# Second expert mixture: down product with tokens stationary, gates applied as broadcast columns, sum kept in token rows

## What was changed

The down product has the hidden activations of 128 tokens as its stationary operand and the expert's weights as its moving one, so that `Y` holds token rows; a chunk takes four products of 128 columns in place of one of 512. The gates, already multiplied by the block's gain in one more small GpSimd step, are read as a broadcast column by VectorE's multiply. GpSimd adds experts 0, 1 and 2 to the residual, VectorE expert 3. Steps `cbc`, `last` and `back` are gone, with the six `keep_clock` matmuls at the last group's `back`.

```diff
-PE_AT = {..., "down": 6.44, "cbc": 12.83, "back": 103.94, "nxT": 110.9, ...
+PE_AT = {..., "down": 6.44, "nxT": 110.9, ...
-ACT_AT = {..., "tanh": -0.24, "cbc": 13.22, "nxT": 109.82, ...
+ACT_AT = {..., "tanh": -0.24, "nxT": 109.82, ...
-    "combine": 28.32, "last": 101.93, "back": 107.18, "a_ln": 107.28, ...
+    "combine": 28.32, "a_ln": 107.28, ...
-POOL_AT = {..., "acc": 31.22, ...
+POOL_AT = {..., "acc": 30.5, ...
-TAIL_FILL = {"back": 6, "nxT": 3, "q": 3, "wo": 14, "f_u": 18}
+TAIL_FILL = {"nxT": 3, "q": 3, "wo": 14, "f_u": 18}
...
# SyncE, step "x"
-                    sp.wait_ge(*m_given_back(("back", i - 2)))
+                    sp.wait_ge(summed, E1 * (i - 2) + 1)
...
# GpSimd
+                elif what == "acc" and i % E1 < E1 - 1:
+                    pool.wait_ge(combine_done, i + 1)
+                    if i > 0:
+                        pool.wait_ge(summed, i)
+                    base = xin[i // E1 % 2] if i % E1 == 0 else xmid
+                    nc.gpsimd.tensor_tensor(xmid[:, :, :], base[:, :, :], yn[i % 2][:, :].rearrange("p (j d) -> p j d", j=TG), ALU.add).then_inc(summed, 1)
-                elif what == "acc" and i % E1 in (1, 2):
-
-                    pool.wait_ge(combine_done, i + 1)
-                    if i > 1:
-                        pool.wait_ge(acc_added, i // E1 * 3 + i % E1 - 1)
-                    nc.gpsimd.tensor_tensor(acc[:, :], acc[:, :], part[:, :], ALU.add).then_inc(acc_added, 1)
...
+                    nc.gpsimd.tensor_scalar(gw[:, :, :], gw[:, :, :], tg[:, 2:3], None, ALU.mult).then_inc(pool_gates, 1)
...
-                    pool.wait_ge(*m_given_back(("back", i)))
+                    pool.wait_ge(summed, E1 * (i + 1))
...
# ScalarE
-                if what == "cbc":
-                    if i >= 2:
-                        act.wait_ge(combine_done, i - 1)
-                    nc.scalar.activation(cbc[i % 2][:, :], bank[:, :], ACT.Copy).then_inc(emptied, 1)
...
# VectorE, step "combine"
-                    dve.wait_ge(*m_given_back(("cbc", i)))
-                    if e == 0 and g > 0:
-                        dve.wait_ge(m_full, m_at["back", g - 1] + 1)
-                    if i > 1:
-                        dve.wait_ge(acc_added, 3 * g + max(e - 1, 0))
-                    dst = acc if e == 0 else part
-                    nc.vector.tensor_tensor(dst[:, :], Y[:, :], cbc[i % 2][:, :], ALU.mult).then_inc(combine_done, 1)
-                elif what == "last":
-
-                    dve.wait_ge(combine_done, E1 * (i + 1))
-                    dve.wait_ge(acc_added, 3 * i + 2)
-                    nc.vector.tensor_tensor(acc[:, :], acc[:, :], part[:, :], ALU.add).then_inc(acc_added, 1)
-                elif what == "back":
-                    if i >= 1:
-                        dve.wait_ge(xr_made, i)
-                    nc.vector.scalar_tensor_tensor(xmid[:, :, :], bank[:, :].rearrange("p (j d) -> p j d", j=TG), tg[:, 2:3],
-                                                   xin[i % 2][:, :, :], ALU.mult, ALU.add).then_inc(emptied, 1)
-                    dve.wait_ge(emptied, earlier + 1)
+                    if e == 0:
+                        dve.wait_ge(gates_done, g + 1)
+                    if i >= 2:
+                        dve.wait_ge(summed, i - 1)
+                    nc.vector.tensor_tensor(yn[i % 2][:, :].rearrange("p (j d) -> p j d", j=TG), Y[:, :].rearrange("p (j d) -> p j d", j=TG),
+                                            gates[g % 2][:, :, e:e + 1].broadcast_to([P, TG, D]), ALU.mult).then_inc(combine_done, 1)
+                    if e == E1 - 1:
+                        dve.wait_ge(combine_done, i + 1)
+                        dve.wait_ge(summed, i)
+                        nc.vector.tensor_tensor(xmid[:, :, :], xmid[:, :, :], yn[i % 2][:, :].rearrange("p (j d) -> p j d", j=TG), ALU.add).then_inc(summed, 1)
                 elif what == "a_ln":
+                    dve.wait_ge(summed, E1 * (i + 1))
...
# TensorE
-                if what in ("back", "nxT", "q") and i == NG - 1:
+                if what in ("nxT", "q") and i == NG - 1:
                     keep_clock(TAIL_FILL[what])
...
-                if what == "cbc":
-
-                    g, e = i // E1, i % E1
-                    pe.wait_ge(gates_done, g + 1)
-                    for j in range(TG):
-                        ins = nc.tensor.transpose(bank[:, j * P:(j + 1) * P], gates[g % 2][:, j, e:e + 1].broadcast_to([P, P]), ident[:, :])
-                    ins.then_inc(m_full, 1)
...
-                    nc.tensor.matmul(Y[:, :], w2_f[:, e, cs], h32[i % 3][:, :], start=(c == 0), stop=(c == FC - 1)).then_inc(down_done, 1)
-                elif what == "back":
-                    pe.wait_ge(acc_added, 3 * (i + 1))
                     for j in range(TG):
-                        ins = nc.tensor.transpose(bank[:, j * P:(j + 1) * P], acc[:, j * P:(j + 1) * P], ident[:, :])
-                    ins.then_inc(m_full, 1)
+                        t = slice(j * P, (j + 1) * P)
+                        ins = nc.tensor.matmul(Y[:, t], h32[i % 3][:, t], w2_f[:, e, cs], start=(c == 0 and j == 0), stop=(c == FC - 1 and j == TG - 1))
+                    ins.then_inc(down_done, 1)
```

More of the change, by code:

```diff
@@ L49 @@
 GROUP = 96.0
-PE_AT = {"xnT": -22.71, "logits": -16.05, "up": -1.24, "down": 6.44, "cbc": 12.83, "back": 103.94, "nxT": 110.9, "q": 111.4, "s": 118.2,
+PE_AT = {"xnT": -22.71, "logits": -16.05, "up": -1.24, "down": 6.44, "nxT": 110.9, "q": 111.4, "s": 118.2,
     "pt": 124.29, "pv": 126.04, "wo": 147.6, "f_xt": 181.33, "f_g": 184.32, "f_u": 184.68, "f_ht": 202.83, "f_dn": 208.18,
     "qs": 115, "rT": 143.5}
-ACT_AT = {"xnT": -21.52, "logits": -8.93, "tanh": -0.24, "cbc": 13.22, "nxT": 109.82, "q": 110.19, "exp": 120.17, "pt": 124.92,
+ACT_AT = {"xnT": -21.52, "logits": -8.93, "tanh": -0.24, "nxT": 109.82, "q": 110.19, "exp": 120.17, "pt": 124.92,
     "f_xt": 184.51, "f_g": 185.55, "f_ht": 202.94, "qs": 116, "rT": 144}
 DVE_AT = {"mix": -37.37, "ln": -30.97, "lnx": -24.4, "xnT": -18.39, "logits": -12.72, "places": -8.44, "gated": 1.52, "swiglu": 3.35,
-    "combine": 28.32, "last": 101.93, "back": 107.18, "a_ln": 107.28, "a_lnx": 108.87, "mask": 110.34, "q": 110.01, "max": 120.71,
+    "combine": 28.32, "a_ln": 107.28, "a_lnx": 108.87, "mask": 110.34, "q": 110.01, "max": 120.71,
     "o": 145.67, "wo": 149.7, "f_ln": 173.87, "f_x0": 178.18, "f_x2": 179.55, "f_gu": 187.21, "f_h0": 192.03, "f_h2": 196.04,
     "f_dn": 212.4, "qs": 116.6, "rs": 140.42, "mix2": -34.4}
-POOL_AT = {"gather": -81.42, "ln": -28.71, "logits": 3.52, "acc": 31.22, "resid": 103.86, "a_ln": 105.86, "f_ln": 170.25, "f_x1": 179.75,
+POOL_AT = {"gather": -81.42, "ln": -28.71, "logits": 3.52, "acc": 30.5, "resid": 103.86, "a_ln": 105.86, "f_ln": 170.25, "f_x1": 179.75,
     "f_x3": 184.72, "f_h1": 192.91, "f_h3": 198.01}
@@ L64 @@
         "chunk": ("up", "down", "tanh", "gated", "swiglu"),
-        "expert": ("cbc", "combine", "acc"),
+        "expert": ("combine", "acc"),
         "quad": ("s", "pt", "pv", "exp", "max")}
@@ L83 @@
 QUAD = GROUP / 16
-M_STEPS = {"s", "pt", "rT", "wo", "f_xt", "f_g", "f_u", "f_ht", "f_dn", "cbc", "xnT", "logits", "back", "nxT", "q", "qs"}
+M_STEPS = {"s", "pt", "rT", "wo", "f_xt", "f_g", "f_u", "f_ht", "f_dn", "xnT", "logits", "nxT", "q", "qs"}
 def unit_of(b):
@@ L338, in flamingo_kernel @@
         tanh_done, gated_done, swiglu_done = (sem(n) for n in ("tanh_done", "gated_done", "swiglu_done"))
-        combine_done, acc_added = sem("combine_done"), sem("acc_added")
+        combine_done, summed = sem("combine_done"), sem("summed")
         stats0, ve0_made, rstd0_done, ln0_done = sem("stats0"), sem("ve0_made"), sem("rstd0_done"), sem("ln0_done")
@@ L377, in flamingo_kernel @@
         m_at = numbered(pe_order, M_STEPS)
-        freed = m_at["back", NG - 1]
+        freed = m_at["nxT", NG - 1]
         banks, held, turns = M + [U[1], Y], {}, [0] * (NM + 2)
@@ L664, in _ @@
                     nc.gpsimd.tensor_scalar(gw[:, :, 1], gt[:, :], -0.5, 0.5, ALU.mult, ALU.add).then_inc(pool_gates, 1)
-                    pool.wait_ge(pool_gates, 2 * i + 1)
+                    if i == 0:
+                        pool.wait_ge(gains_made, 2)
+                    pool.wait_ge(pool_gates, 3 * i + 1)
+                    nc.gpsimd.tensor_scalar(gw[:, :, :], gw[:, :, :], tg[:, 2:3], None, ALU.mult).then_inc(pool_gates, 1)
+                    pool.wait_ge(pool_gates, 3 * i + 2)
                     pool.wait_ge(gate_places, i + 1)
@@ L669, in _ @@
                     ins.then_inc(pool_gates, 1)
-                    pool.wait_ge(pool_gates, 2 * i + 2)
+                    pool.wait_ge(pool_gates, 3 * i + 3)
                     nc.gpsimd.tensor_tensor(gates[i % 2][:, :, :], gates[i % 2][:, :, :], oh[:, :, :], ALU.add).then_inc(gates_done, 1)
@@ L796, in _ @@
                     bank, emptied, _ = m_bank(step)
-                if what == "cbc":
-                    if i >= 2:
-                        act.wait_ge(combine_done, i - 1)
```

(13 more changed lines are left out.)

## The computation

```python
def _L0_ffn_ref(x, router_w, router_b, w1, w3, w2):      # T = 32*128 tokens, d = 128, F = 512, e = 4, K = 2
    logits = xf @ router_w + router_b
    probs = jax.nn.softmax(logits, axis=-1)
    top_p, top_i = jax.lax.top_k(probs, K)
    top_p = top_p / jnp.sum(top_p, axis=-1, keepdims=True)
    gates = jnp.zeros((T, e), xf.dtype).at[jnp.arange(T)[:, None], top_i].add(top_p)
    h = jax.nn.silu(jnp.einsum('td,edf->etf', xf, w1)) * jnp.einsum('td,edf->etf', xf, w3)
    expert_out = jnp.einsum('etf,efd->etd', h, w2)
    out = jnp.einsum('te,etd->td', gates, expert_out)
...
x = x + jnp.tanh(g_ffn[0]) * _L0_ffn_ref(_layernorm(x, axis=-1), ...)
x = x + jnp.tanh(g_xattn[1]) * _L1_xattn_ref(_layernorm(x, axis=-1), ...)
```

## Where the time went without the edit

| | |
|---|---|
| measured runs | 1066.99, 1069.65, 1071.5 us |
| profiled execution, own time | 1071.77 us |
| span of the profile | 1070.0 us |
| mean granted TensorE clock | 0.939 of full |
| PE busy | 883.2 us (83%) |
| VectorE busy | 725.0 us (68%) |
| ScalarE busy | 555.0 us (52%) |
| GpSimd busy | 411.3 us (38%) |

### Profiler output for the unedited kernel

How to read it: one execution, slowest core, us unless ns; L and a number is a source line. 1 busy time by engine, 2 the same in 40 slices (tenths; PEclk the granted TensorE clock), 3 DMA queues, 4 the chain that set the end, 5 groups by cost and what they waited for, 6 DMA issues and landing times.

```text
span 1070.0 us, 16537 instructions
## 1 busy us (share of the span) xinstructions
PE 883.2 (83%) x4784; PEld 603.3 (56%) x4784; DVE 725.0 (68%) x1791; ACT 555.0 (52%) x1744; POOL 411.3 (38%) x503
## 2 busy tenths in 40 slices
PE   6451299999549798899899989989988998988887
PEld 6330188888435555556555555655655655555555
DVE  3624367666447659669868867976986886766675
ACT  2722066666312266566556556655646655565761
POOL 3377743333440402523443263352354323323231
PEclk9965599999869999999999999999999999999998
DMA  9699768766220000111020111112111011010100
GB/s 261 240 350 370 258 207 284 262 247 223 91 52 0 24 20 13 34 33 21 16 48 14 31 43 18 18 33 40 19 20 41 16 29 19 13 25 13 34 8 11
DMA packets 140349, 93.61 MB, mean 87 GB/s; under 512 B 79866, under 2 KB 120292, under 8 KB 136292
## 3 DMA queue, kind: packets, MB, share of 16 engines
q1 hardware_dynamic: 135108, 82.06, 25.9%
q0 software_dynamic: 4096, 8.40, 2.6%
q10 hardware_dynamic: 1056, 2.10, 0.7%
HBM read 59.46 MB, written 33.06 MB: 86 GB/s over the span
## 4 chain that ended last, share of the span: by engine, by line
PE 47%; DVE 18%; POOL 14%; issue 9%; ACT 9%; DMA 2%; SPq 1%; DVEq 0%; ACTq 0%; POOLq 0%
POOL xs_dram L588 6%; PE U L1211 5%; PE U L1215 5%; PE U L1212 5%; PE Y L1377 5%; ACT pr L834 4%; PE M L1427 3%; PE M L1455 2%; PE M L1468 2%; DVE h L1091 2%; PE OA L1439 2%; PE M L1422 1%; POOL h_v L628 1%; POOL h_v L626 1%; PE M L1416 1%
## 5 line engine op out<-in xcount | busy, mean ns | idle before, releaser
L834 ACT ACTIVATE pr<-M,nmax 128x128 f32<-128x128 f32 x512 | 180.6, 370 | 49.6 <-DVE nmax L1147 49.3
L839 ACT ACTIVATE pT<-M 128x512 f32<-128x512 f32 x121 | 72.6, 600 | 140.8 <-PE M L1427 140.8
L1377 PE MATMUL Y<-h,w_f 128*128 128x512 f32 x256 | 140.6, 636 | 0.0
L1211 PE MATMUL U<-xn_hi,w_hi 128*128 128x512 f32 x256 | 118.5, 463 | 4.0 <-DVE h L1095 2.1
L1091 DVE SCALAR_TENSOR_TENSOR h<-h,U 128x512 f32<-128x512 f32 x128 | 87.3, 682 | 50.0 <-ACT h L805 50.0
L834 ACT ACTIVATION_READ_ACCUMULATOR pr<-M,nmax 128x1 f32 x512 | 107.2, 209 | 0.0
L805 ACT ACTIVATE h<-U 128x512 f32<-128x512 f32 x128 | 76.5, 598 | 56.6 <-PE U L1215 48.3
L1215 PE MATMUL U<-xn_lo,w_hi 128*128 128x512 f32 x256 | 102.2, 399 | 0.0
L1212 PE MATMUL U<-xn_hi,w_lo 128*128 128x512 f32 x256 | 102.0, 399 | 0.0
L1147 DVE TENSOR_REDUCE nmax<-M 128x4 f32<-128x512 f32 x128 | 86.8, 678 | 20.6 <-PE M L1422 20.2
L992 DVE TENSOR_TENSOR h_lo<-h,h_hi 128x512 fp32r<-128x512 f32 x92 | 63.7, 692 | 54.6 <-POOL h_hi L613 50.0
(11 more groups left out here) (374 smaller groups left out, 1987.6 us busy)
## 6 DMA issues: line engine op xcount, KB each, us to landing
wt<-w_dram SPq DMA_DIRECT2D x23, 1024.0 KB, 4.8
w_dram<-wt SPq DMA_DIRECT2D x8, 1024.0 KB, 8.4
xs_dram<-xr SPq DMA_DIRECT2D x1, 5888.0 KB, 19.5
ys_dram<-acc SPq DMA_DIRECT2D x12, 256.0 KB, 2.2
key_stack<-k_dram SPq DMA_DIRECT2D x192, 16.0 KB
wt<-k_dram SPq DMA_DIRECT2D x192, 16.0 KB
ys_dram<-part SPq DMA_DIRECT2D x11, 256.0 KB, 2.2
pr<-in_L_xattn_W SPq DMA_DIRECT2D x8, 256.0 KB, 6.5
```

Of the source, the lines that this page charges most:

```text
L834: done = nc.scalar.activation(pr[i % 2][:, c], bank[:, c], ACT.Exp, bias=nmax[i % 4][:, r:r + 1], scale=-1.0, accum_out=rsum[b % 2][:, HB ...
L1211: nc.tensor.matmul(dst, w_hi, x_hi, start=start, stop=False)
L1377: nc.tensor.matmul(Y[:, :], w2_f[:, e, cs], h32[i % 3][:, :], start=(c == 0), stop=(c == FC - 1)).then_inc(down_done, 1)
```

## A guess before measuring

TensorE was taken as the fullest engine, 80.6 of 89.0 us in the steady stage; 17.6 us removed and 4 us given back left 13.6 us less work, about 80% of it counted: 11 us, hence 1058.5 us, range 1049 to 1068 us.

## Measured

Change in run time: +1.4%.

The changed kernel took 1084.24 us (median, 1082.68 to 1086.87), the kernel before 1070.58 us beside it: a ratio of 1.0143, 95% interval 1.0118 to 1.0168. It is slower by 1.4%, or about 14 to 15 us. The profiled span is 1081.1 us against 1070.0, the mean granted clock 0.928 against 0.939.

What follows compares the result with a forecast made beforehand.

Steps and rivals of the forecast that it cites:

- 17.6 us of transposes less: On TensorE: four gate transposes for each of 32 experts-times-groups and four per eight `back` steps, 40 x 0.44 us, removed.
- 4 us of split product more: On TensorE: a chunk's down product, as four products of 128 columns, 0.89 in place of 0.86 us, over 128 chunks.
- 80% of TensorE's saving comes back in the time: Whole kernel: of 13.6 us less TensorE work, about 80%, 11 us, was to show in the time, giving 1058.5 us.
- room: GpSimd, busy 36.2 of 89.0 us in the steady stage, was to take one more addition of 1.3 us per group.
- The rival: Third GpSimd addition holds up quantising, or new loads no longer hide: 2 us per group, 1074.5 us; slower given 0.07.
- the 11 us of gain: Whole kernel: about 80% of TensorE's 13.6 us less work, the forecast's saving in time.
- the shorter hand-over: Group's end: transposes, their wait and VectorE's addition from the bank vanish; brings little by itself, GpSimd being on the last group's chain.

## Looking back

### Why the prediction was wrong

The forecast was 1058.5 us, 1% faster; the kernel became 1.4% slower, at 1084.24 us against 1070.58 us. The main cause is that the removed transposes, with a new GpSimd addition in the midst of the quantising of the feed-forward block's input, left TensorE idle for 2.8 to 3.0 us in one piece twice in a group. Behind ten of the twelve such waits between 440 and 972 us it ran at 1.2 in place of 2.4 GHz for a while, some 7 us of a group of 92 us. A group grew from 88.4 to 92.1 us. With six unread matmuls put into each of the two waits, the clock was 1.00 and a group took 89.6 us; with the addition moved behind the quantising as well, 88.5 us. With both, and nothing of the change undone, the kernel took 1066.55 us, 0.3% under the kernel before (0.12 to 0.48%).

**The sum of TensorE's work held.** The forecast was 17.6 us of transposes less and 4 us of split product more. In the chain of waits four gate transposes take 0.44 us and, when issued twice, 0.87 us, and a chunk's down product takes 0.89 us in place of 0.86. The load of 128 tokens' activations ahead of every short product is hidden, and the split is not what costs.

**The step that failed: 80% of TensorE's saving comes back in the time.** It was inferred from TensorE being busy for 80.6 of 89.0 us. That is a share over a whole group, and the transposes didn't stand where TensorE was the limit. With the gate transposes of the kernel before issued twice, 14 us more work cost 1.2 us (interval -0.2 to 2.6); with one in place of four, the other three left out, 10.6 us less work gained 1.2 us (interval -0.3 to 2.8). That is about a tenth of its length, with a clock that was slightly better in the first case. In groups at full clock the doubled transposes cost 0.25 us for 1.76 us of work, and the reduced ones gained nothing. So this work is worth between nothing and a seventh of its length. TensorE's waits give and take instead: the total wait for the quantised input, 13.1 us in six groups, was 8.8 us with the doubled transposes and 17.0 us with the reduced ones. The row that would have told it was there before: the transposes of this input (`f_xt`) wait for GpSimd 12 times, 1.1 us each on average, and each time directly behind a gate transpose.

**The clock was not asked about.** The forecast took it as 1.00, as it was in the steady stage, and missed that this clock was held in part by the very work that it counted as a gain. In the changed kernel, after a wait in one piece of 2.77 us ahead of `f_xt`, the granted clock in the next 4 us was about 0.6 (0.57 from 656 to 660 us). In the kernel before, after two pieces of 1.10 and 1.05 us at the end of the same group, it stayed at 1.00. With six unread matmuls, some 1.4 us, in each long wait the changed kernel took 1073.42 us, though the addition stayed where it was. With the gate transposes of the kernel before issued twice the mean clock rose from 0.943 to 0.947. The Trainium skill says in "TensorE: Matmul & The Clock Gate", Part 1, that this engine's clock has two levels and that how busy it was lately decides between them; the trace agrees, with 1.00 in all six groups of the kernel with the filled waits and a fall behind ten of the twelve open ones. The length of one wait does not settle it, though: the clock also fell behind two of thirteen waits of 1.6 to 1.7 us, in the kernel with the reduced gate transposes and in the one with the moved addition, and held behind a wait of 2.96 us. What decides in such a case stays open.

**The GpSimd addition was costed by its length, not by its place.** GpSimd is busy 36 of 89 us, which was read as room. But expert 0's addition of 1.27 us lands between two steps of the quantising, on which TensorE waits, and it stretches VectorE's step between them from 0.29 to 1.38 us. Placed behind the quantising, it left the changed kernel at 1073.71 us. In the kernel before, whose clock between 440 and 972 us was 0.98 to 1.00 with it too, one more such addition at that place cost 0.34% (0.21 to 0.47%), or 3.6 us, though it set the quantising back by 0.7 and not 1.1 us. In the changed kernel, moving it gave back 1%: the longer wait was followed by a fall of the clock in five of six groups, the shorter one in one of six.

**The rival came near for the wrong reason.** The forecast named this hold-up as a way to the other side, with 2 us in each of eight groups and "nothing gained elsewhere". Yet its sum takes the 11 us of gain off again, and comes to 1074.65 and not 1074.5 us. Without the gain it would have been 1085.65 us, close to the 1084.24 us measured. But the hold-up by itself is 1.1 us a group; the rest of the loss is the clock, which the rival does not have.

**The end of a group.** The forecast put little on the shorter hand-over there. In the steady stage this held: with the clock held and the addition moved, three groups took 88.53, 88.55 and 88.52 us, against 88.37 to 88.43 us in three groups of the kernel before. Where the 0.3% lies that this kernel is faster is not shown. The stretch behind the layer norm of the last group is 91.5 us long in it, and 90.7 us in the kernel before, so that it isn't there; and the start of the first group varies by 3.3 us between runs that don't have the change.

What also stays open is which other hand-overs set the 88.5 us of a group. It is the same in the kernel before (88.43) and in the changed one with both edits (88.52), with less work on TensorE and ScalarE in the latter, apart from the unread matmuls in the waits.

### What to carry to other kernels

Before counting an instruction's length as a gain, look at what its engine does right behind it: if it waits there for another engine, the removal mostly makes that wait longer. On TensorE a wait that grows in one piece can cost more than the work that was in it, so check the granted clock behind the longest waits, and keep cheap matmuls in them if it falls. Price an operation that moves to an engine with room by the steps between which it lands, since a 1.3 us addition in one place and 5 us later differed by 1% of a 1084 us kernel.

### What the runs showed of the hardware

The clock does not fall after every such wait. In one group of the changed kernel waits of 2.96 us (until 535.44 us) and of the same 2.77 us were both followed by full speed. TensorE's timeline there, and the granted clock of the 4 us from there on:

```profile
565.59 0.41 PE L1433 MATMUL M<-ident,late 128*128 128x128 f32 x2 [2.77 <-POOL late L630]
```

```profile
565.50:569.50 4.00, 3.82 (x18) 1.00 0.09 25
```

The group around it took 89.59 us, against 92.05 to 92.27 us for the three groups behind it, where the clock fell.

Nor are short waits safe. In the kernel before, at one of six ends of a group, the clock fell behind waits of 1.01 and 1.05 us with 1.1 us of work between them; at the other five the same pattern was followed by 1.00:

```profile
444.27 1.09 PE L1427 MATMUL M<-ident,pr 128*128 128x128 f32 x4 [1.05 <-ACT pr L834]
```

```profile
444.20:448.20 4.00, 3.93 (x15) 0.57 0.23 66
```

In the changed kernel with unread matmuls, whose longest wait was 1.7 us, the clock was 1.00 in all six stretches from 440 to 972 us.

GpSimd's work slows VectorE's, depending on the operands. VectorE's addition of two SBUF operands takes 0.69 us alone (after, 358.45 us) and 1.85 us (before) or 2.19 us (after, 620.30 us) beside GpSimd's work, and `x_m`, with one SBUF operand, 1.38 in place of 0.29 us (0.28 to 0.30 us in all 15 cases of the kernel before, 1.38 or 1.39 us in seven of 15 after); the multiplies that read `Y` from PSUM stay at 0.67 to 0.69 us in all 32 cases, also with the broadcast gate column. The Trainium skill says in "GPSIMD Engine Reference", section 1, Specifications, that GpSimd's way to SBUF is shared with VectorE and that VectorE's instructions with two SBUF inputs, or in a mode that uses both ports, contend with it. The trace agrees for the addition with two inputs, at 0.69 against 2.19 us; for `x_m` it shows the stretching but not the mode.
